# An attention and mixture-FFN block on eight cores: the last 256 queries in two halves, and another order of work at the end

### Which function is being tuned?

```python
def layernorm(x): return (x - mean(x)) / sqrt(var(x) + 1e-5)        # over the last axis

# x: 16 x 2048 x 1024; 16 heads of 64
xn = layernorm(x)
q = heads(xn @ Wq + bq)
k = heads((xn @ Wk + bk) @ Wl + bl)
v = heads((xn @ Wv + bv) @ Wl + bl)
u = softmax(q @ k.T / 8) @ v
x = x + layernorm(u @ Wo + bo)                                      # z, called x2 in the kernel

xn3 = layernorm(x)
gate = softmax(xn3 @ router_W.T + router_b)                         # 6 experts
w = gate kept at its two largest, divided by (their sum + 1e-6), 0 elsewhere
y = xn3 @ base_W.T + base_b + (xn3 @ shared_A.T) @ shared_B.T
    + sum over e of w[e] * ((xn3 @ routed_A[e].T) @ routed_B[e].T)  # rank 16
out = x + layernorm(y)
```

### Which lines change?

The last eight units (256 queries each) become sixteen of 128 queries: first eight for tile c, then eight for tile d. Such a unit has four steps, each of 512 keys, so that an exponential still has 128x1024 elements; its score matmuls are twice as many and half as wide. Tile c's projection, `ln3`, `tr3` and `h_group` enter the list of pieces that are taken during attention, together with the work of the tiles a and b in front of it, and the rate for the last 15 counts is 5.5. Tile c's gates, `tr_h` and `y_group` stay for the end, where they are placed between tile d's steps (`last_tile`). The norm and sum of every tile but d are on POOL; for d the apply, the sum and the output's DMA are made in two halves of 512 columns.

```diff
         def u_ready(n):
-            return state["tail"] or n // 2 in u_tok and ...
+            if n >= NT - 2:
+                return n in u_last and clock["m"] >= u_last[n][1] + 1
+            return (n // 2 in u_tok and ...)
...
             rt = ln_rstd(kind, n % 4, ag)
-            if state["tail"]:
-                yt = ln_apply("S", kind, n % 4, out[:], out[:], rt)
-                def add_x():
-                    done(P.op("V", lambda v: v.tensor_tensor(out[:], out[:], x[:], ALU.add), yt, *toks))
-                ...
-            else:
+            if n < NT - 1:
                 yt = ln_apply("G", kind, n % 4, out[:], out[:], rt)
-                done(P.op("G", lambda g: g.tensor_tensor(out[:], out[:], x[:], ALU.add), yt, *toks))
+                done(P.op("G", lambda g: g.tensor_tensor(out[:], out[:], x[:], ALU.add), yt, *toks), None)
+                return
+
+            def half(i):
+                o, r = out[:, i * 512:(i + 1) * 512], x[:, i * 512:(i + 1) * 512]
+                yt = ln_apply("S", kind, n % 4, o, o, rt)
+                adds.append(lambda: done(P.op("V", lambda v: v.tensor_tensor(o, o, r, ALU.add), yt, *toks), i))
+            half(0)
+            half(1)
...
-        n_tail = len(filler)
-        c, d = NT - 2, NT - 1
-        add(lambda: tr_u(c), 2.0, lambda: u_ready(c))
-        add(lambda: tr_u(d), 2.0)
-        filler += z_group(c, 0) + z_group(c, 1) + z_group(d, 0)
-        add(flush)
-        filler += z_group(d, 1)
-        ...
+        n_mid = len(filler)
+        a, b, c, d = range(NT - 4, NT)
+        add(lambda: tr_u(c), 2.0, lambda: u_ready(c))
+        gates(a, 0)
+        z0 = held(z_group(c, 0), past(("u", c), 1))
+        filler += z0[:4] + t3_of(b) + z0[4:]
+        gates(a, 1)
+        z1 = z_group(c, 1)
+        filler += z1[:4] + th_of(a) + z1[4:]
+        y0, y1 = y_of(a, 0), y_of(a, 1)
+        filler += y0[:4] + h_of(b) + y0[4:] + y1[:2]
+        add(lambda: ln3(c), 0.0, past(("z", c), 3))
+        filler += y1[2:]
+        gates(b, 0)
+        filler += t3_of(c)
+        gates(b, 1)
+        y0, y1 = y_of(b, 0), y_of(b, 1)
+        filler += y0[:2] + th_of(b) + y0[2:5] + h_of(c) + y0[5:] + y1
+        n_keep = len(filler)
+        gates(c, 0)
+        gates(c, 1)
+        filler += th_of(c) + y_of(c, 0) + y_of(c, 1)
+        n_keep = len(filler) - n_keep
+
+        def last_tile():
+            ...
+            tr_u(d)
+            drain(0, 3.0)
+            run(z_group(d, 0))
+            run(z_group(d, 1))
+            drain(n_keep - 3)
+            flush()
+            ln3(d)
+            drain(0)
+            tr3(d)
+            run(h_group(d))
+            y0, y1 = y_group(d, 0), y_group(d, 1)
+            run(y0[:8])
+            gate_a(d)
+            gate_b(d)
+            run(y1[:8])
+            tr_h(d)
+            run(y0[8:])
+            run(y1[8:])
+            flush()
...
+        NU = 120
         def where(g):
+            if g < 8 * NU:
+                ...
+            u, s = divmod(g - 8 * NU, 4)
+            return NU + u, s, s == 3, 1, 7, u % 8, u // 8
...
+            n, w = (2, 256) if half is None else (4, 128)
+            if half is not None:
+                qa = qa[:, half * 128:(half + 1) * 128]
...
             if m < NM - 31:
                 return min(max(left, 0.0) / (NM - 31.0 - m), 6.0)
-            return min(max(left + part2, 0.0) / max(NM - 10.0 - m, 1.0), 6.0)
+            if m < NM - 15:
+                return min(max(left + part2, 0.0) / (NM - 15.0 - m), 6.0)
+            return 5.5
```

More of the change, by code:

```diff
@@ L694, in build_nc @@
         u_tok = {}
+        u_last = {}
         u_free = [None, None]
@@ L698, in build_nc @@
         res = {}
-        z_out = {}
+        z_out, z_half = {}, []
         fb_tok = {}
@@ L736, in u_ready @@
         def u_ready(n):
-            return state["tail"] or n // 2 in u_tok and len(u_tok[n // 2][1]) == (8 if n < 16 else 1) and clock["m"] >= u_tok[n // 2][2] + 1
+            if n >= NT - 2:
+                return n in u_last and clock["m"] >= u_last[n][1] + 1
+            return (n // 2 in u_tok and len(u_tok[n // 2][1]) == (8 if n < 16 else 1)
+                    and clock["m"] >= u_tok[n // 2][2] + 1)
         def load_u(n):
@@ L760, in mm @@
                 return r
-            tok = P.op("T", mm, u_tok[n // 2][0] if last else u_ld[n], bfree[b])
+            tok = P.op("T", mm, u_last[n][0] if last else u_ld[n], bfree[b])
             urow_free[s] = tok
@@ L773, in norm_add @@
             rt = ln_rstd(kind, n % 4, ag)
-            if state["tail"]:
-                yt = ln_apply("S", kind, n % 4, out[:], out[:], rt)
-                def add_x():
-                    done(P.op("V", lambda v: v.tensor_tensor(out[:], out[:], x[:], ALU.add), yt, *toks))
-                if n >= NT - 2:
-                    adds.append(add_x)
-                else:
-                    add_x()
-            else:
-                yt = ln_apply("G", kind, n % 4, out[:], out[:], rt)
-                done(P.op("G", lambda g: g.tensor_tensor(out[:], out[:], x[:], ALU.add), yt, *toks))
+            if n < NT - 1:
+                yt = ln_apply("G", kind, n % 4, out[:], out[:], rt)
+                done(P.op("G", lambda g: g.tensor_tensor(out[:], out[:], x[:], ALU.add), yt, *toks), None)
[6 more added lines that the diff above has]
+            half(1)
         def flush():
-            adds.pop(0)()
+            while adds:
+                adds.pop(0)()
         def z_group(n, h):
@@ L801, in evict, with done @@
                     slot, xt = res[n]
-                    def done(tok2):
+                    def done(tok2, half):
                         z_out[n] = xload["free"][slot] = tok2
+                        if half is not None:
+                            z_half.append(tok2)
                     norm_add(n, "z", x2[xs], xst[slot], ag, done, xt)
@@ L816, in ln3 @@
             done_at(("x", n))
-            ln_stats("x", n % 4, 0, x2[xs][:, 0:512], z_out[n])
-            a = ln_stats("x", n % 4, 1, x2[xs][:, 512:1024])
+            ln_stats("x", n % 4, 0, x2[xs][:, 0:512], z_half[0] if n == NT - 1 else z_out[n])
+            a = ln_stats("x", n % 4, 1, x2[xs][:, 512:1024], z_out[n])
             ag = ln_aggr("x", n % 4, a)
             rt = ln_rstd("x", n % 4, ag)
-            xn3_tok[n] = ln_apply("S" if state["tail"] else "G", "x", n % 4, xn3[s][:], x2[xs][:], rt, xn3_free[s],
+            xn3_tok[n] = ln_apply("S" if n == NT - 1 else "G", "x", n % 4, xn3[s][:], x2[xs][:], rt, xn3_free[s],
                                   fb_tok["a1"])
@@ L933, in evict, with done @@
                     ag = ln_aggr("y", n % 4, a)
-                    def done(tok2):
+                    def done(tok2, half):
                         x2_free[xs] = tok2
-                        y_free[ys] = P.dma("Y", qy[ys], dout[seq, t * 128:(t + 1) * 128, :], y_sb[ys][:], tok2)
+                        lo, hi = (0, D) if half is None else (half * 512, (half + 1) * 512)
+                        y_free[ys] = P.dma("Y", qy[ys], dout[seq, t * 128:(t + 1) * 128, lo:hi],
+                                           y_sb[ys][:, lo:hi], tok2)
                     norm_add(n, "y", y_sb[ys], x2[xs], ag, done)
@@ L951, in build_nc, with t3_of, h_of, th_of @@
         at_late = []
-        for n in range(NT):
-            cur = n < NT - 2
+        def t3_of(n):
+            return [(2.0, lambda: tr3(n), past(("x", n), 3))]
+        def h_of(n):
+            return held(h_group(n), past(("t", n), 1))
+        def th_of(n):
+            return [(0.25, lambda: tr_h(n), past(("gb", n), 1))]
+        def y_of(n, h):
+            y = y_group(n, h)
+            return y[:8] + held(y[8:], past(("h", n), 1))
+        def gates(n, i):
+            if i == 0:
+                add(lambda: gate_a(n), 0.0, past(("e", n), 1))
+            else:
+                add(lambda: gate_b(n), 0.0, past(("ga", n), 1))
+        for n in range(NT - 2):
             tu = [(2.0, lambda n=n: tr_u(n + 1), past(("l", n + 1), 2))] if n + 1 < NT - 2 else []
-            if cur:
-                z0 = held(z_group(n, 0), past(("u", n), 1))
-                filler += z0[:4] + ([] if late(n + 1) else tu) + z0[4:6]
+            z0 = held(z_group(n, 0), past(("u", n), 1))
+            filler += z0[:4] + ([] if late(n + 1) else tu) + z0[4:6]
             if n > 1:
-                add(lambda n=n: gate_a(n - 2), 0.0, past(("e", n - 2), 1))
-            if cur:
-                filler += z0[6:]
+                gates(n - 2, 0)
+            filler += z0[6:]
             if n + 2 < NT - 3:
@@ L968, in build_nc @@
                 add(lambda n=n: load_u(n + 2), 0.0, lambda n=n: u_ready(n + 2))
[L969 to L974, removed]
+            z1 = z_group(n, 1)
+            filler += z1[:4] + (t3_of(n - 1) if n > 0 else []) + z1[4:6]
             if n > 1:
[L976 to L979, removed]
+                gates(n - 2, 1)
+            filler += z1[6:]
+            h = h_of(n - 1) if n > 0 else []
```

(78 more changed lines are left out.)

### What does the profiler show before the change?

The page is one execution under the profiler, slowest core; times in us unless marked ns, Lnnn a source line. Parts: engine busy times, 40 slices in busy tenths (PEclk is TensorE's granted clock), DMA queues, the critical chain, the costliest instruction groups (busy, mean ns, idle before and its releaser), DMA issues.

```text
span 1447.3 us, 43388 instructions; the slowest of 8 cores (1437.5 to 1447.3 us)
## 1 busy us (share of the span) xinstructions
PE 1328.5 (92%) x17136; PEld 817.5 (56%) x17136; DVE 709.0 (49%) x1663; ACT 1047.0 (72%) x1139; POOL 419.8 (29%) x585
## 2 busy tenths in 40 slices
PE   5878999999999999999988999989999999999863
PEld 2335676666666666665555555655555555556431
DVE  0452343323232333333224667676767667667654
ACT  0355777777777777777767888878888888887541
POOL 3120111100010000000004655655556555556431
PEclk9999999999999999999999999999999999999886
DMA  9931112202020110022942122311222221122020
GB/s 146 203 119 47 36 39 67 69 15 57 15 64 24 42 44 27 24 77 57 128 109 79 54 74 75 118 61 66 75 91 67 87 75 66 62 67 89 31 74 29
DMA packets 66103, 99.40 MB, mean 69 GB/s; under 512 B 30080, under 2 KB 41728, under 8 KB 65392
## 3 DMA queue, kind: packets, MB, share of 16 engines
q1 hardware_dynamic: 56784, 82.51, 18.2%
q0 software_dynamic: 8832, 13.06, 6.4%
q10 hardware_dynamic: 288, 1.05, 0.2%
HBM read 76.56 MB, written 33.09 MB: 76 GB/s over the span
## 4 chain that ended last, share of the span: by engine, by line
PE 76%; DVE 8%; issue 5%; ACT 5%; DMA 3%; POOL 2%; DVEq 0%; ACTq 0%; POOLq 0%; SPq 0%
PE fb L372 34%; PE sc L1059 17%; PE av L1089 15%; ACT p_sb L1076 4%; PE fb L424 4%; DVE gt L877 2%; DMA wl_sb<-wl 1%; PE sc L372 1%; PE fb L834 1%; DVE x L795 1%; PE fb L759 1%; PE av L372 1%; ACT xn L270 1%; PE sc L1061 1%; PE fb L317 1%
## 5 line engine op out<-in xcount | busy, mean ns | idle before, releaser
L1076 ACT ACTIVATE p_sb<-sc 128x1024 bf16<-128x1024 f32 x1024 | 992.1, 1024 | 267.3 <-PE sc L1061 264.6
L1089 PEld LDWEIGHTS av<-v_sb,p_sb 128*128 128x128 bf16 x8192 | 321.3, 98 | 98.0 <-issue 4.1
L1059 PE MATMUL sc<-q_sb,k_sb 64*128 64x256 bf16 x2048 | 331.2, 272 | 17.9 <-ACT p_sb L1076 16.4
L1089 PE MATMUL av<-v_sb,p_sb 128*128 128x65 bf16 x8192 | 340.4, 193 | 0.5 <-ACT p_sb L1076 0.5
L1061 PE MATMUL sc<-q_sb,k_sb 64*128 64x256 bf16 x2048 | 333.4, 273 | 0.0
L1059 PEld LDWEIGHTS sc<-q_sb,k_sb 64*128 64x128 bf16 x2048 | 144.3, 94 | 86.2 <-issue 50.1
L261 POOL TENSOR_SCALAR rsa<-sta 128x1 f32<-128x1 f32 x32 | 7.2, 226 | 544.9 <-DVE sta L256 404.7
L1061 PEld LDWEIGHTS sc<-q_sb,k_sb 64*128 64x128 bf16 x2048 | 140.9, 94 | 0.0
L372 PE MATMUL fb<-bw_sb,x3fm 128*128 128x512 bf16 x488 | 139.2, 388 | 1.0 <-DVE x3fm L246 0.9
L372 PE MATMUL fb<-wo_sb,ut 128*128 128x512 bf16 x480 | 132.7, 383 | 2.9 <-DVE rT L1107 1.5
L372 PE MATMUL fb<-xfm,wq_sb 128*128 128x512 bf16 x512 | 129.5, 381 | 0.0
(11 more groups left out here) (190 smaller groups left out, 1485.1 us busy)
## 6 DMA issues: line engine op xcount, KB each, us to landing
xst<-x SPq DMA_DIRECT2D x64, 512.0 KB, 4.5
out<-y_sb SPq DMA_DIRECT2D x32, 512.0 KB, 3.1
urow<-u_scr SPq DMA_DIRECT2D x30, 256.0 KB, 4.7
u_scr<-u SPq DMA_DIRECT2D x64, 64.0 KB, 2.3
q_scr<-kq SPq DMA_DIRECT2D x32, 128.0 KB, 2.7
q_sb<-q_scr SPq DMA_DIRECT2D x4, 1024.0 KB, 7.0
u_scr<-u_sb SPq DMA_DIRECT2D x8, 512.0 KB, 3.4
wkT_sb<-wkT POOLq DMA_DIRECT2D x8, 256.0 KB, 13.0
```

Source lines behind the costliest of these rows:

```text
L1059: t.matmul(sc[slot][:, ci * 256:(ci + 1) * 256], k_sb[0:64, j, c * 128:(c + 1) * 128], qa[0:64], start=True, stop=True, tile_position=(0, 0))
L1076: exp_tok[g] = P.op("S", lambda a: a.activation(ps[:], sc[slot][:], AF.Exp, bias=-SHIFT, scale=1.0), tok, av_tok.get(g - 4))
L1089: r = t.matmul(av[u % 2][:, o:o + 65], ps[:, h * 512 + ci * 256 + qh * 128:h * 512 + ci * 256 + (qh + 1) * 128], v_sb[:, j, c * 130 + h * ...
```

### What were the times without the change?

| what | value |
|---|---|
| time, median of 3 runs | 1450.06 us (1449.22 to 1450.44) |
| the profiled execution's own time | 1448.89 us |
| its span, slowest core (7) | 1447.3 us |
| spans of the eight cores | 1437.5 to 1447.3 us |
| busy: PE, ACT, DVE, POOL | 92%, 72%, 49%, 29% of the span |
| mean granted TensorE clock, core 7 | 0.978 |
| matmuls, weight loads | 17136 each |

### What was predicted before the run?

TensorE was taken to set the pace until attention ends, then some 50 us of chain with TensorE nearly idle. Near 16 us saved, 8 said to come back, 8 remain as gain: 1442 us, range 1434 to 1452.

### What happened to the run time?

Faster: a run takes 0.76% less time than it did.

| what | before | after |
|---|---|---|
| time, median of 4 runs | 1449.9 us | 1438.95 us (1437.72 to 1439.82) |
| ratio, with its 95% interval | | 0.9924 (0.9907 to 0.9941) |
| the profiled execution's own time, its span | 1448.89 us, 1447.3 us | 1439.33 us, 1437.8 us (core 4) |
| spans of the eight cores | 1437.5 to 1447.3 us | 1430.6 to 1437.8 us |
| last 64 attention steps, mean of the cores | 86.9 us (84.2 to 89.8) | 89.1 us (88.1 to 90.1) |

A forecast was written before the change was run, and what follows sets the result against it.

The forecast's parts named there:

- c's projection: Behind attention: c's 16 projection matmuls no longer stand in front of d's, saving 3.63 us.
- c's early work: Within attention: c's projection, transposes and router matmuls move where TensorE has little room, costing 3.63 and about 2 us.
- the wait of d's norm for c's: Behind attention: the second norm no longer waits for the first tile's, saving about 6 us.
- d's gates and output behind c's FFN: At the end: d no longer waits for c's last nine matmuls (3.31 us), evictions and statistics; some 5 us in all.
- The saving behind attention: Stretch after the last attention step: three things leave the chain and norms run in halves, near 16 us saved.
- The sums on POOL: At the end: c's sum on POOL meets d's gates on DVE about once, costing 2 us.
- The cost within attention: In attention: c's moved work takes 3.63 and about 2 us, doubled score matmuls and unit ends 1 to 3 us.
- the split: Last attention units: doubled score matmuls and unit ends may cost 1 to 3 us.
- The way to a slower time: Weight-bound narrow score matmuls and leftover pieces end attention 12 us later, tail saves 8: 1454 us; slower had chance 0.16.
- The two norms in halves: Behind attention: two norms done in halves save about 1 us more.

The follow-up runs named there:

- the split alone: Kernel before with its last eight units made into sixteen of 128 queries, c and d still behind attention in the old order: 1448.89 us, ratio 0.9978.

### Why was the prediction right?

The forecast was 1442 us with a range from 1434 to 1452; measured were 1438.95 (before: 1449.9). The main cause: only one tile's chain is left behind attention, and the tile in front, a stage ahead of it, does its gates and its 18 FFN matmuls in that chain's waits. The stretch behind attention fell from 52.6 to 39.5 us on the mean of the cores, while the last 64 attention steps grew by 2.2 us. The first half of this was forecast. The second half lies in the change but has no term in the prediction, which put c's rest at nothing.

- **Both halves are needed.** With c's early work kept within attention but c's FFN finished in front of d, the stretch was 49.9 us and the kernel as slow as before (ratio 0.9997, 0.9986 to 1.0008). With the queries whole and both tiles behind attention, the better of two orders that let c's FFN fill d's waits reached 47.7 us and a ratio of 0.9968 (0.9955 to 0.9980); the other gained nothing. The prediction added its three savings (c's projection, the wait of d's norm for c's, and d's gates and output behind c's FFN) up as if each stood alone; the runs show that they hang together: c's FFN can fill d's waits only when c has its router done. Even so the fill cost about 1.7 us, the time by which c's matmuls and evictions delayed d's transpose and its copy.
- **The saving behind attention, put at 16 us, was about right.** With two sums on POOL left out the stretch measured 35.6 us, 17.0 less than before. That is the saving without what the sums cost, and with the fill's cost in it.
- **The sums on POOL, put at 2 us, cost 3.8 us.** The forecast was that c's sum would meet d's gates once, as it did: a DVE operation of 160 ns (median) took 2.04 us. It left out that tile b's sum comes behind attention too: it held back the first POOL step of d's projection norm (1.59 us behind its statistics, 0.16 without the sum) and c's gates, with an operation of 1.35 us.
- **The cost within attention was the term that was mis-sized.** It was put at 3.63 and about 2 us for c's early work and at 1 to 3 us for the split, 6.6 to 8.6 us in all; the last 64 steps grew by 2.2 us. With the split alone they were 0.8 us longer than before, so c's projection, transposes and router matmuls, with the new pacing, added about 1.4.
- **Why that work came cheap is in part the granted clock.** On the mean a core spent 8.7 of these steps' microseconds at a granted clock of 0.50 before, and 5.5 after. Two cores before were granted 1.00 throughout and took 84.1 and 84.2 us; three with 16 to 17 us at 0.50 took 89.7 and 89.8. Among cores with the same 3.4 us at 0.50 the steps took 84.5 us before (one core), 86.7 and 86.8 with the split alone (two) and 88.2 after (three). By these the change costs 3.7 us at like clock, 2.2 of them for the split, as forecast, and 1.4 for the moved work, where 5.6 was forecast; the clock gave 1.5 us of the 3.7 back. Cores with 6.8 us at 0.50 put the moved work higher, at 2.4 to 3.0 (87.1 to 87.6 us with the split alone; 90.0 and 90.1 after, but for one core with 88.1). The rest fits waits of TensorE that were there to be filled: from 1360 to 1380 us the two cores before at 1.00 throughout were busy 13.35 and 12.73 of 20 us. No run isolates this.
- **The prediction's own sum has a slip.** Its costs add up to 8.6 to 10.6 us, not to 8; by them the gain would have been 5 to 7 us and the time 1443 to 1445. Measured were 2.2 us within attention and 3.8 for the sums, 6.0 in all, against 17.0 saved. That 1442 lies so near is thus in part luck: the slip and the sums, put too low, hide part of a cost within attention that was put far too high.
- **The way to a slower time did not come about.** Narrow score matmuls start every 0.05 to 0.06 us, wide ones every 0.11, so weight loads did not bound them; and behind the last value matmul only three matmuls of b's FFN were left.
- **The two norms in halves, put at 1 us, gave 0.3.** From the start of the final apply to the end of the final sum it took 2.31 us (1432.79 to 1435.10) against 2.58 before (1441.75 to 1444.33). The first norm of d in halves gained nothing, since its first sum stood behind c's gates on DVE until 1410.35 us.

### What carries over to other kernels?

Where two tiles finish a kernel side by side, both are in the same waits at the same time, and neither can fill the other's; bring one of them a stage ahead, then give its remaining work to the other's waits. Here either measure alone gained 0 to 4.6 us, and both together 11. Put matmuls that fill a wait behind whatever of the last tile is ready next: in one order that was run here the last tile's transpose was ready and stood 4.5 us behind such matmuls. Before you move a sum to an idle engine, look at what else that engine, or one that it holds up, has to do for the last tile.

### What did the runs show of the hardware?

A POOL sum of two 128x1024 operands held up a DVE operation with two operands of one column each until it ended: 2.04 us from 1422.06 us, ending at 1424.10, where the sum of 2.34 us ended at 1424.08; 0.16 us with the sum left out. The Trainium skill, page "SBUF — State Buffer", section "Who interferes with whom", says that a DVE instruction with two SBUF inputs contends with a GpSimd instruction that reads SBUF, that the shared port pair is an exclusive lock, and that issue order decides who blocks. The trace agrees: the sum had started first, and the DVE operation took 2.04 instead of 0.16 us. It also shows that the smallest operands are no protection.

The norm's apply on POOL did the same in one place, in the run with c's FFN finished in front of d: a DVE operation of 6 columns, multiplied by one column, took 1.06 us and ended at 1404.02, where the apply ended at 1404.00. Over the kernel after, the same operation takes 0.23 us at the median.

```profile
1402.81 1.19 POOL L272 TENSOR_SCALAR y_sb<-y_sb,rsy 128x1024 f32<-128x1024 f32 x1 [0.18 <-POOL rsy L263]
...
1402.96 1.06 DVE L896 TENSOR_SCALAR gt<-gt 128x6 f32<-128x6 f32 x1
```

Score matmuls on 64 of the 128 rows, 128 columns wide, were not held up by their weight loads of 0.09 us each: pairs of them, which run at the same time, started 0.05 to 0.06 us apart. The Trainium skill, page "TensorE: Matmul & The Clock Gate", section "Back-to-back issue gap", gives about 81 ns for each matmul of 128 columns in a stream of loads and matmuls. For these pairs the trace measured less, and the measurement decides.

The matmuls that fill waits were dearer here by the clock. In the kernel after:

```profile
1409.75 0.32 PE L911 MATMUL sc<-identb,hm 128*112 128x128 bf16 x1 [5.75 <-DVE hm L897]
1409.87 3.62 PE L372 MATMUL av<-bw_sb,x3fm 128*128 128x512 bf16 x8
```

and in the kernel before:

```profile
1434.69 1.89 PE L372 MATMUL fb<-bw_sb,x3fm 128*128 128x512 bf16 x8
```

In the kernel after, TensorE had waited 5.75 us when c's FFN matmuls began, and the first eight took 3.62 us; eight such matmuls in the kernel before took 1.89 us, with other matmuls close in front of them and a granted clock of 1.00 from 1430 to 1440 us. From 1410 to 1420 us the kernel after was granted 0.72 on the mean, so part of that stretch ran at 1.2 GHz instead of 2.4.
